# Twelve raw edge groups instead of ten, spread over 96 key tiles in bodies of sixteen

## The diff under test

Twelve groups are parked raw instead of ten, so 84 raw fetches of 128 rows run ahead of the table's end and 14 fewer gathers from the table behind it. A half body is eight tiles instead of six: seven gathered groups and one raw one. A body is sixteen tiles, six bodies cover 96 tiles, and the last two tiles are written out plainly; the loop of plain pairs of tiles is gone. As seven is odd, the slot in which a half body begins, and with it the PSUM bank of the lookups and of the raw sum, follows from the first gathered group of the half. The raw groups' loads on the DMA queue move to tiles 9 and 10 of a body in place of 7 and 8. The middle section and the output pairs keep their groups, in number and place.

```
-NS = 10
+NS = 12
 NSE = NS * K
 ZA = NS
-BT = 12
+HT = 8
+BT = 2 * HT
 NB = NS // 2
-TQ = (NT - ZA - 2) // 2
...
-        LOOK, SUM = ((0, 1, 2, 3, 4), (5, 6)), {5: 0, 11: 1}
+        LOOK = ((0, 1, 2, 3, 4), (5, 6))
+        BGT = BT - 2
 
         def body_of(r):
 
-            a, at_ = r // 6, r % 6
-            return a, at_, a, 1 - a
+            a, at_ = r // HT, r % HT
+            first = a * (HT - 1)
+            return a, at_, first % 2, (first + HT - 1) % 2, first
 
         def tiles_in_bodies(engine, step):
 
             def body(b):
                 for r in range(BT):
-                    g = r - r // 6
-                    gathered = (b * 10 + g, b * 5 + g // 2, g % 2) if r % 6 != 5 else None
+                    g = r - r // HT
+                    gathered = (b * BGT + g, b * (BGT // 2) + g // 2, g % 2) if r % HT != HT - 1 else None
                     step(b * BT + r, b * (BT // 2) + r // 2, r % 2, gathered, b, r)
-
-            def plain(i, it, s):
-                step(i, it, s, (i - NS, it - NS // 2, s), NB, 0)
 
             body(0)
             with engine.Fori(1, NB - 1) as b:
                 body(b)
             body(NB - 1)
-            with engine.Fori(NB * BT // 2, TQ) as it:
-                plain(it * 2, it, 0)
-                plain(it * 2 + 1, it, 1)
-            for i in range(2 * TQ, NT):
-                plain(i, i // 2, i % 2)
+            for i in range(NB * BT, NT):
+                g = i - NS
+                step(i, i // 2, i % 2, (g, g // 2, g % 2), NB, 0)
...
-                    if r == 7:
+                    if r == HT + 1:
                         sp_stash_rows(sp, b * 2 + 1)
-                    if r == 8 and not constant(b, NB - 1):
+                    if r == HT + 2 and not constant(b, NB - 1):
                         sp_stash_sources(sp, b * 2 + 2)
...
-                        dve_stash_add(dve, n, into, b * 10 + a * 5 + 5)
+                        dve_stash_add(dve, n, into, b * BGT + (first + HT - 1))
...
-                        pe_stash_look(pe, n, look, LOOK[at_ - 1], b * 10 + a * 5 + 1)
+                        pe_stash_look(pe, n, look, LOOK[at_ - 1], b * BGT + (first + 1))
...
-                        pe_stash_sum(pe, n, into, b * 10 + a * 5 + 4)
+                        pe_stash_sum(pe, n, into, b * BGT + (first + HT - 2))
```

More of the change, by code:

```diff
@@ L1812, in tile @@
                         clear_sums(i + ZA)
-                    a, at_, look, into = body_of(r)
+                    a, at_, look, into, first = body_of(r)
                     stashed = not constant(b, NB)
```

## The program it belongs to

```
xn = layernorm(x)
H = l2_normalize_rows(xn)
msg = (H @ W_gcn)[src] * dinv[src] * dinv[dst]         # 212,500 edges
z_local = segment_sum(msg, dst) + b_gcn
z_global = beta / n * (H @ (H.T @ H) @ W_V)
gnn = l2_normalize_rows(relu(z_local + z_global))
q, k, v = split(xn @ w_qkv.T)                          # 8 heads of 64
k, v = instance_norm(k), instance_norm(v)
mix = (q @ (k.T @ v) / n) @ w_out.T + b_out            # linear attention, per head
x = x + gnn + mix
x = x + shared_mlp(layernorm(x)) + top2_of_4_experts(layernorm(x))
```

## The kernel as it stood

| | before |
|---|---|
| median of three runs (lowest to highest) | 2331.53 us (2327.11 to 2332.08) |
| the profiled execution: its time, its span | 2326.1 us, 2324.3 us |
| TensorE busy | 1911.1 us (82%) |
| GpSimd busy | 1653.5 us (71%) |
| gathers from the table (GpSimd) | 1591, mean 971 ns busy; 563.4 us idle ahead of them, 516.7 of it "issue" |
| VectorE busy, ScalarE busy | 1397.6 us (60%), 950.2 us (41%) |
| chain that ended last, by engine | POOL 35%, PE 28%, issue 19%, DVE 8%, DMA 7% |

### One profiled run, no edit

The page is one execution under the profiler, slowest core; times in us unless marked ns, Lnnn a source line. Parts: engine busy times, 40 slices in busy tenths (PEclk is TensorE's granted clock), DMA queues, the critical chain, the costliest instruction groups (busy, mean ns, idle before and its releaser), DMA issues.

```text
span 2324.3 us, 51823 instructions
## 1 busy us (share of the span) xinstructions
PE 1911.1 (82%) x16790; PEld 1379.8 (59%) x16790; DVE 1397.6 (60%) x4852; ACT 950.2 (41%) x2520; POOL 1653.5 (71%) x1693
## 2 busy tenths in 40 slices
PE   4008998999988888757999899989989899898787
PEld 4005666666665555545667666666667666676565
DVE  9796665656654444334666665666666566665554
ACT  6674444444443334312433443433434343343322
POOL 7747776767677777777777777777777777777760
PEclk9999999999999999888999999999999999999988
DMA  9796665666656565655666565566566566566650
GB/s 326 253 370 203 204 195 179 192 183 206 176 169 173 164 173 165 187 169 159 176 177 174 172 177 171 165 177 176 167 175 175 171 175 172 173 170 174 176 156 15
DMA packets 186359, 424.84 MB, mean 183 GB/s; under 512 B 36323, under 2 KB 102926, under 8 KB 186110
## 3 DMA queue, kind: packets, MB, share of 16 engines
q0 software_dynamic: 107072, 331.26, 49.7%
q1 hardware_dynamic: 79038, 90.56, 12.0%
HBM read 380.41 MB, written 41.28 MB: 181 GB/s over the span
## 4 chain that ended last, share of the span: by engine, by line
POOL 35%; PE 28%; issue 19%; DVE 8%; DMA 7%; ACT 2%; DVEq 0%; POOLq 0%; ACTq 0%
POOL G L295 35%; PE bank L469 6%; PE bank L314 6%; DMA G<-table,sidx 6%; PE bank L782 4%; DMA table<-G 2%; PE bank L650 2%; PE bank L515 2%; PE bank L405 1%; PE bank L901 1%; PE bank L933 1%; DVE G L1494 1%; DVE wg L1500 1%; PE bank L908 1%; PE bank L522 1%
## 5 line engine op out<-in xcount | busy, mean ns | idle before, releaser
L295 POOL DMA_INDIRECT G<-table,sidx x1591 | 1544.8, 971 | 563.4 <-issue 516.7
L314 PE MATMUL bank<-oh,G 128*128 128x64 bf16 x9546 | 350.0, 200 | 227.4 <-DMA G<-table,sidx 197.8
L314 PEld LDWEIGHTS bank<-oh,G 128*128 128x128 bf16 x9546 | 330.5, 103 | 274.0 <-issue 153.6
L469 PE MATMUL bank<-wkv,arena 128*128 128x512 f32 x784 | 368.3, 614 | 0.0
L782 PE MATMUL bank<-arena,w 128*128 128x256 f32 x1176 | 293.6, 402 | 0.0
L782 PEld LDWEIGHTS bank<-arena,w 128*128 128x128 f32 x1176 | 232.8, 202 | 59.4 <-issue 25.3
L469 PEld LDWEIGHTS bank<-wkv,arena 128*128 128x128 f32 x784 | 150.0, 203 | 149.7 <-issue 149.7
L791 ACT ACTIVATE arena<-bank,hb 128x256 f32<-128x256 f32 x294 | 123.2, 470 | 276.2 <-PE bank L782 275.9
L495 DVE TENSOR_REDUCE arena<-arena 128x16 f32<-128x1024 f32 x98 | 119.4, 1219 | 171.0 <-ACT arena L480 170.9
L650 PE MATMUL bank<-mp,arena 128*128 128x512 f32 x392 | 184.7, 593 | 0.0
L301 DVE TENSOR_TENSOR oh<-dloc,iota_w 128x448 bf16<-128x448 bf16 x228 | 141.6, 621 | 13.5 <-issue 13.4
(11 more groups left out here) (261 smaller groups left out, 3025.0 us busy)
## 6 DMA issues: line engine op xcount, KB each, us to landing
G<-table,sidx POOLq DMA_INDIRECT x1591
arena<-in_x SPq DMA_DIRECT2D x194, 128.0 KB, 3.3
table<-G SPq DMA_DIRECT2D x49, 384.0 KB, 5.0
out_rows<-arena SPq DMA_DIRECT2D x97, 128.0 KB
zT<-in_x SPq DMA_DIRECT2D x13, 896.0 KB, 13.8
arena<-stash SPq DMA_DIRECT2D x10, 896.0 KB
stash<-w POOLq DMA_DIRECT2D x23, 384.0 KB
arena<-srow SPq DMA_DIRECT2D x10, 448.0 KB, 4.6
```

The source lines that it names most:

```text
L295: pool.indirect_dma_start(G[:, s * K + j, :], None, table, bass.IndirectOffsetOnAxis(ap=sidx[:, n:n + 1], axis=0)).then_inc(S[f"gat{s}"], 16)
L314: last = nc.tensor.matmul(AGG[s][:, c, :], G[:, s * K + j, o_:o_ + P], oh[:, s, j, :], start=(j == 0 and part == 0 and c == 0), stop=(j == ...
L469: last = nc.tensor.matmul(pb[bank][:, :], ttk[:, s, c, :], wkv[:, c, half * INNER:(half + 1) * INNER], start=(c == 0), stop=(c == 1))
```

## Forecast, written ahead of the run

TensorE was taken to bound the key-tile bodies, GpSimd the plain tiles. The stage falls from 811 to 780 us, 31 us less, against about 9 us at the start: net 22 to 24 us, 2308 us, range 2294 to 2322 us.

## Measured

The edit hardly moved the run time (+0.26%).

The changed kernel is slower: 2332.8 us (median of 22 runs, 2327.5 to 2342.3) against 2327.8 us for the kernel before, timed beside it in 22 runs (2319.4 to 2332.1). The ratio is 1.0026 with a 95% interval of 1.0018 to 1.0034. The forecast was 2308 us, with a range of 2294 to 2322 us.

What follows compares the result with a forecast made beforehand.

Steps and rivals of the forecast that it cites:

- The 31 us that the key-tile stage was to give: Key-tile stage: 811 us before, 780 us after the change, so 31 us less, on the path.
- in the bodies TensorE does: Key-tile bodies: TensorE sets the pace, busy 43.9 us of each 47.7 us half body; GpSimd sets it in plain tiles.
- the forecast's picture: Key-tile stage: TensorE short in the bodies, GpSimd in the plain tiles at 8.8 us each; evening out gives 31 us.
- A half body of eight was put at 63.5 us: New half body: TensorE busy 58.4 us, 63.5 us at the old 92% share; GpSimd needs 61.7 us.
- The forecast's 1.28 us for a gather: Plain key tiles: 255 gathers in 325.9 us, 1.28 us each or 8.8 us for a group and its tile.
- The case in which the forecast saw itself fail: Key-tile stage: two gather slots too few, half body 67 us, stage 822 us, total about 2351 us; slower by over 0.2%: 0.07.
- it summed the old stage to 811 us: Key-tile stage before the change: 10 half bodies of 47.7 us plus 38 plain tiles of 8.8 us, 811 us.
- The price of the start: Before the first gather: fourteen more raw fetches, 3.7 MB in all, cost about 9 us.
- Both mechanisms named for it: At the start: added traffic while DMA engines are full and the table is written; added fetches possibly last before the first gather.

## Review

### Why the prediction was wrong

The change made the kernel 0.26% slower (1.0018 to 1.0034), about 5 us, where a gain of 22 to 24 us was forecast.

**The main cause.** The 31 us that the key-tile stage was to give were not there, and the later start was. From the first gather to the last key tile the stage took 818.2 us against 820.0 us: there was no slack to even out, since GpSimd and TensorE were about equally full in the bodies, and GpSimd's waits for a free slot took back 13.2 of the 17.5 us of gathers that it was spared. The start cost 7.3 us in the profiles (first gather at 180.7 us for 173.4 us); with only the 14 additional raw fetches left out, the changed kernel measured 1.0005 of the kernel before instead of 1.0026, so they cost about 5 us in the timed runs (0.21%, uncertain by about 0.14%), which is the size of the loss.

**The step that failed: "in the bodies TensorE does" set the pace.** The forecast took TensorE's busy share of 92% in the old half bodies (six tiles, five gathered groups and a raw one) for its limit, put their 47.7 us down to TensorE and the 8.8 us of a plain tile to GpSimd, and saw 31 us in evening the two out. But GpSimd was nearly as full in the half bodies: 35 gathers 1.25 us apart are 43.8 of the 47.7 us. And TensorE was not at its limit there: with only three of seven gathers issued its own half body came to 44.2 us, in one run. With loads this equal each engine at times waits for the other, through two slots; neither is short where the other has room. Spreading the same ten raw groups over half bodies of eight, with the remaining tiles written out, then measured 1.0009 (0.9999 to 1.0018), where the forecast's picture meant a gain of 18 us. Longer slot waits behind the wraps of the loop, 7.85 and 6.03 us in its trace for 3.36 and 3.10 us before, make up only 7 us of these 18.

**The term that was mis-sized.** A half body of eight was put at 63.5 us; it took 66.5 us, over eleven of them 33 us more. Neither engine needs that much alone: GpSimd 49 x 1.25 = 61.3 us, TensorE 44.2 + 2 x 6.7 = 57.6 us at full clock (6.7 us is a plain tile in the run with three gathers of seven). The rest is waiting. (The forecast's 1.28 us for a gather would make 8.95 us of seven, not its 8.8; at 1.25 us they are 8.75.) The most that 14 gathers less could give was 14 x 1.25 = 17.5 us of GpSimd's time, not 31; and its waits for a free slot grew from 22.8 to 36.0 us, by 13.2 us. A tile without a gathered group frees no slot while TensorE works on its keys, its raw sum and the next tile's keys; GpSimd can fill the two slots in that time and then stands still. In both traces every slot wait above 0.8 us but one ends 10 to 17 us after a raw sum began. So a raw group doesn't hand GpSimd the 8.8 us of a group as free time. The case in which the forecast saw itself fail, two slots too few and a half body of 67 us, was the right mechanism and nearly the right size for the half body. The price that it gave, 2351 us, was too high; about half of the excess is that it summed the old stage to 811 us where it really took 820.0, with 56.6 us up to the first raw sum.

**What part the loop has.** The three longest slot waits (5.5 to 7.6 us) lie right behind the wraps of the loop of sixteen tiles, where its body starts again, and in the trace the chain from TensorE's 2.7 us wait to GpSimd's 7.58 us is plain. Together they are 19.6 us without the gaps, against 5.9 us behind the two wraps of the old loop: in the traces all the growth of the slot waits sits there, and not behind the other raw tiles. With all bodies written out the changed kernel fell to 0.9980 of the kernel before and its slot waits to 18.3 us. But the kernel before, written out in the same way, fell to 0.9965. Writing out gained both kernels some 10 us; that the wraps cost the changed one more is not resolved in the timed runs, so they are not shown to be what made the change slower.

**What held.** The price of the start was put at 9 us; it was 7.3 us in the profiles and about 5 us in the timed runs. Both mechanisms named for it show: the last write of the table was issued 3.3 us later (172.6 us for 169.3), and GpSimd's raw fetches became the last thing before the first gather, for the other 4.0 us. With ten groups GpSimd idled 20.1 us there; 14 more fetches and their parkings took it past that, and the last parking was issued at 178.7 us.

**How the profile would have told.** One row of the bodies before held it, that of the gathers from 233.35 to 662.5 us:

```profile
L295 POOL DMA_INDIRECT G<-table,sidx x316 | 305.3, 966 | 125.1 <-issue 97.3 <-PE bank L314 27.8
```

Three quarters of GpSimd's idle time, 315 x 0.30 = 94 of 125 us, were the gaps of 0.30 us between two gathers. An engine whose idle time is mostly made of such fixed gaps is close to its pace, whatever its busy share of 70 to 72% says. The Trainium skill (Perfetto Trace Analysis, DMA Instruction - SWDGE) says that the profiler's end of a DMA that GpSimd issues is when its descriptors are made, not when the data have moved. The trace agrees: a gather is shown for 0.95 us, and the landing that TensorE waits for shows in the chain of the old key-tile stage as 3.0 to 3.6 us more.

What stays open: how much of the loss the wraps carry (1.0015 written out against 1.0026 with loops, uncertain by about 0.002), why the 12 us that the written-out stage gave in one trace don't show in the timed runs, and whether a third slot would let raw groups pay, which was not tried.

### What to carry to other kernels

Before work is moved off an engine that "has room elsewhere", count that engine's instructions times their start-to-start distance in the stretch, not its busy time; if the product nearly fills the stretch, as 43.8 of 47.7 us did here, the engine has no room to give. Where a producer may run only two buffers ahead, a long pause of its consumer doesn't become stored lead, and moving work to the consumer can return less than the producer's time for it: here, with the longer waits behind the wraps of the loop, 17.5 us of gathers became 1.8 us of the stage. Work put into idle time ahead of a barrier is free only up to that idle time: 14 more fetches, with the waits for their transfers, moved the last parking by 26 us (152.7 to 178.7 us) where 20 were idle.

### What the runs showed of the hardware

At the three wraps of the loop of sixteen tiles VectorE stood 5.2 to 6.25 us and TensorE 1.8 to 2.7 us without waiting for anything that the profile shows; at the two wraps of the loop of twelve tiles VectorE stood 5.3 to 5.5 us and TensorE ran on, until it waited 2.9 to 3.0 us for VectorE. Code written out over all 98 key tiles had neither wait at these places, and was 9 to 12 us faster (in the kernel before, the loop of plain pairs of tiles was written out as well).

After the 2.72 us of idle time at one wrap the granted clock in the next 6.4 us was 0.57, close to the lower level of 1.2 GHz, and eight matmuls took 6.37 us instead of 3.60:

```profile
454.80:461.20 6.40, 6.40 (x11) 2.74 (x11) 2.51 (x3) 1.00 (x3) 1.89 (x2) 0.57 0.61 230
```

At the other two wraps TensorE stood 2.00 and 1.82 us; the granted clock in the 6.4 us after them was 0.73 and 1.00, and the same eight matmuls took 5.29 and 3.60 us.

The Trainium skill (TensorE: Matmul & The Clock Gate, Part 1) states that idle time takes the array's clock to half its rate. The row of 0.57 agrees with it; behind the shortest of the three waits the clock did not fall.
